# The order of maxima, scaled pieces and half tiles in the V stage of a transformer layer on eight cores

**Profiler page.** One profiled execution on the slowest core, in us unless ns is written; L12 is line 12 of the kernel. 1 busy time (PEld: TensorE's weight loads), 2 busy tenths in 40 slices (PEclk: granted clock), 3 DMA queues, 4 the chain that ended last, 5 costly groups with the idle time before them and its releaser, 6 DMA issues.

```text
span 5166.1 us, 60205 instructions; the slowest of 8 cores (5145.8 to 5166.1 us)
## 1 busy us (share of the span) xinstructions
PE 4921.4 (95%) x22620; PEld 2224.1 (43%) x22620; DVE 1694.2 (33%) x2160; ACT 1200.0 (23%) x1816; POOL 702.2 (14%) x840
## 2 busy tenths in 40 slices
PE   4899799999979999999999999999999999989997
PEld 1344344444434444444444444444444444434443
DVE  5544323554533267820123231012322102232102
ACT  4422244333323322210012221011222001221100
POOL 1000010121112152301111000111100011110011
PEclk9999899999989999999999999999999999999998
DMA  6587676788864876521264111126411113611111
GB/s 191 155 235 220 172 213 193 230 244 252 239 227 168 268 264 207 183 71 41 72 232 171 56 39 49 41 100 219 167 44 39 49 37 113 196 51 39 50 36 43
DMA packets 244415, 725.39 MB, mean 140 GB/s; under 512 B 22944, under 2 KB 88480, under 8 KB 207264
## 3 DMA queue, kind: packets, MB, share of 16 engines
q1 hardware_dynamic: 102048, 448.87, 27.1%
q0 software_dynamic: 56064, 205.55, 13.0%
q10 hardware_dynamic: 86016, 67.13, 4.0%
HBM read 616.60 MB, written 104.86 MB: 140 GB/s over the span
## 4 chain that ended last, share of the span: by engine, by line
PE 86%; DMA 7%; DVE 4%; ACT 1%; issue 1%; POOL 0%; SPq 0%; ACTq 0%; DVEq 0%; POOLq 0%
PE pb L1288 34%; PE pb L1289 34%; PE pb L1250 7%; PE pb L1252 7%; DMA af<-wqk 3%; PE pb L1216 2%; PE pb L1218 2%; DMA af<-wpr 1%; DMA af<-wfc 1%; DVE st L905 1%; DMA ah<-vd 1%; ACT af L522 0%; DVE ah L810 0%; DVE st L799 0%; DMA af<-wv 0%
## 5 line engine op out<-in xcount | busy, mean ns | idle before, releaser
L1288 PE MATMUL pb<-ah,a 128*128 128x512 f16 x5120 | 1942.2, 379 | 11.3 <-DVE ah L1059 9.7
L1289 PE MATMUL pb<-ah,a 128*128 128x512 f16 x5120 | 1942.2, 379 | 0.0
L1288 PE MATMUL pb<-ah,ah 128*128 128x512 f16 x3072 | 1168.8, 380 | 45.8 <-DMA ah<-kd 33.4
L1289 PE MATMUL pb<-ah,ah 128*128 128x512 f16 x3072 | 1168.6, 380 | 0.0
L1250 PE MATMUL pb<-ah,ah 128*128 128x512 f16 x2048 | 779.5, 381 | 8.7 <-DVE ah L918 8.7
L1252 PE MATMUL pb<-ah,ah 128*128 128x512 f16 x2048 | 779.3, 380 | 0.0
L1288 PEld LDWEIGHTS pb<-ah,a 128*128 128x128 fp8e4 x5120 | 501.4, 98 | 619.0 <-issue 17.2
L1289 PEld LDWEIGHTS pb<-ah,a 128*128 128x128 fp8e4 x5120 | 501.3, 98 | 605.8 <-issue 3.9
L1288 PEld LDWEIGHTS pb<-ah,ah 128*128 128x128 f16 x3072 | 301.4, 98 | 414.8 <-issue 55.8
L1289 PEld LDWEIGHTS pb<-ah,ah 128*128 128x128 f16 x3072 | 301.4, 98 | 365.9 <-issue 6.9
L1216 PE MATMUL pb<-ah,ah 128*128 128x512 f16 x1024 | 393.1, 384 | 16.9 <-DVE ah L810 10.2
(11 more groups left out here) (146 smaller groups left out, 3096.9 us busy)
## 6 DMA issues: line engine op xcount, KB each, us to landing
af<-wfc POOLq DMA_DIRECT2D x160, 512.0 KB, 6.2
af<-wpr POOLq DMA_DIRECT2D x160, 512.0 KB, 5.5
ah<-kd SPq DMA_DIRECT2D x64, 1024.0 KB, 6.1
ah<-vd SPq DMA_DIRECT2D x64, 1024.0 KB, 5.8
ah<-wod SPq DMA_DIRECT2D x64, 1024.0 KB, 5.9
a<-qfc SPq DMA_DIRECT2D x160, 256.0 KB, 2.6
a<-qpr SPq DMA_DIRECT2D x64, 640.0 KB, 4.0
af<-wqk SPq DMA_DIRECT2D x64, 512.0 KB, 5.6
```

Source lines behind the costliest of these rows:

```text
L1288: e.matmul(bk, stat(k, m, c, 0), moving(k, c, 0), start=c == 0, stop=False)
L1289: mm = e.matmul(bk, stat(k, m, c, 1), moving(k, c, 1), start=False, stop=c == nchunk - 1)
```

**Old kernel.**

| | before |
|---|---|
| time, median of 3 runs (lowest, highest) | 5200.54 us (5171.27, 5263.8) |
| the profiled execution's own time | 5167.94 us |
| its span, slowest core (all cores) | 5166.1 us (5145.8 to 5166.1) |
| PE busy | 4921.4 us (95%) |
| DVE, ACT, POOL busy | 33%, 23%, 14% of the span |
| matmuls of the V stage (L1216 and L1218) | 2 x 1024 |
| matmuls of the Q and K stage (L1250 and L1252) | 2 x 2048 |

**Computes.**

```python
qkv = jnp.einsum('bsh,oh->bso', hidden_states, w_qkv) + b_qkv
q, k, v = jnp.split(qkv, 3, axis=-1)
scores = jnp.einsum('bqh,bkh->bqk', q, k) / scaling
probs = jax.nn.softmax(scores, axis=-1)
context = jnp.einsum('bqk,bkh->bqh', probs, v)
out = jnp.einsum('bsh,oh->bso', context, w_out) + b_out
...
x = _layernorm(x + attn(x)); x = _layernorm(x + ffn(x))
# ffn: h = square(relu(x @ tern(w_fc).T)); h @ tern(w_proj).T
```

**Patch.** In the first X block 12 chunks get staging buffers of their own; eight of them lie in the upper part of the weight ring, so ring entries 10 to 15 of the first block wait for `x_2`. ScalarE scales twelve chunks, and the last four between the first four weight pieces. VectorE takes the w_v maxima among the first five remainders, the maxima of the second X block behind the first weight scale, those of the third before the remainders of the second block, and those of the fourth between them. The transposes for these maxima sit at other places of TensorE's stream. Tiles 4 to 7 of w_v are handled between the remainders of the third and fourth X block (`pre_half`), five tiles (8 to 12) behind them in the first block, then 12, 12 and 11 where it was 5, 12, 12 and 15. The w_out work moves back by one step of 128: the transpose from step 4 to step 5 of each eight, `gather` from 5 to 6, the rounded piece from 6 to 7, and the remainder (`o_rest`) from 7 to the first of the next eight.

```diff
@@ -44,7 +44,7 @@
 VST = [200704, 202752, 204800, 206848]
-XST = [131072 + 2048 * i for i in range(4)]
+XST = [131072 + 2048 * i for i in range(4)] + [RING + 20480 + 2048 * i for i in range(8)]
 WP = [184320, 139264]
@@ -189,16 +189,19 @@
-    PRE = {}
-    for _t in range(4, 9):
-        PRE[(0, _t + 3)] = [_t]
-    for _t in range(9, 21):
-        PRE[(1, _t - 9)] = [_t]
-    for _t in range(21, 33):
-        PRE[(2, _t - 21)] = [_t]
-    for _j in range(12):
-        PRE[(3, _j)] = list(range(33 + _j * 15 // 12, 33 + (_j + 1) * 15 // 12))
-    PREDONE = [10, 34, 58]
+    PRE = {(0, 0): [4, 5, 6, 7]}
+    for _t in range(8, 13):
+        PRE[(0, _t - 1)] = [_t]
+    for _t in range(13, 25):
+        PRE[(1, _t - 13)] = [_t]
+    for _t in range(25, 37):
+        PRE[(2, _t - 25)] = [_t]
+    for _t in range(37, 48):
+        PRE[(3, _t - 37)] = [_t]
+    PREDONE = [18, 42, 66]
+
+    def xst(n):
+        return bf(XST[n if n < 12 else n % 4], 512)
@@ -290,7 +293,7 @@
                         e.wait_ge(sm["vw_p"], 12)
-                    elif j == 0:
+                    elif j == 0 and ob > 0:
                         e.wait_ge(sm["vw_v"], 16 * ob - 4)
@@ -414,7 +417,7 @@
         for q in range(128):
-            if q % 8 == 0 and q > 0:
+            if q % 8 == 1 and q > 1:
                 wo_store(q // 8 - 1)
@@ -510,17 +513,20 @@
             e.wait_ge(sm["x_s"], n + 1)
-            e.activation(xp(b, hc, 0), bf(XST[n % 4], 512), AF.Copy, scale=R64).then_inc(sm["x_1"], 1)
+            e.activation(xp(b, hc, 0), xst(n), AF.Copy, scale=R64).then_inc(sm["x_1"], 1)
+
+        def x_stage(n):
+            b, hc = n // 16, n % 16
+            if n >= 12:
+                e.wait_ge(sm["x_2"], n - 11 if n < 16 else n - 3)
+                e.wait_ge(sm["x_1"], n - 11 if n < 16 else n - 3)
+            e.activation(xst(n), xone(b, hc), AF.Identity, scale=col(SXB + b)).then_inc(sm["x_s"], 1)
...
                 n = b * 16 + hc
-                if n >= 4:
-                    e.wait_ge(sm["x_2"], n - 3)
-                    e.wait_ge(sm["x_1"], n - 3)
-                e.activation(bf(XST[n % 4], 512), xone(b, hc), AF.Identity,
-                             scale=col(SXB + b)).then_inc(sm["x_s"], 1)
+                x_stage(n)
                 if hc > 0:
@@ -549,7 +555,12 @@
-        x_block(0)
+        e.wait_ge(sm["rdy_s"], 1)
+        for n in range(12):
+            x_stage(n)
+            if n > 0:
+                x_piece(n - 1)
+        x_piece(11)
         for r in range(4):
@@ -558,8 +569,13 @@
             e.wait_ge(sm["vw_s"], n + 1)
+            if n >= 10:
+                e.wait_ge(sm["x_2"], n - 5)
             e.activation(ring(n, 0), wraw_v(n // 4)[:, (n % 4) * 512:(n % 4 + 1) * 512], AF.Copy,
                          scale=C63).then_inc(sm["vw_a"], 1)
+            if n < 4:
+                x_stage(12 + n)
+                x_piece(12 + n)
         x_block(1)
@@ -634,7 +650,7 @@
                     store(n - 2)
-                if i % 8 == 6:
+                if i % 8 == 7:
                     t = i // 8
@@ -793,12 +809,26 @@
-        def x_abs(b):
-            for i in range(4):
-                e.wait_ge(sm["l_x%d" % (b * 4 + i)], 16)
-                ch(e.tensor_reduce(col(XMC + 16 * b + 4 * i, 4), xraw(b, i), axis=AX.X, op=AL.max,
-                                   apply_absolute_value=True))
+        def x_abs(b, i):
+            e.wait_ge(sm["l_x%d" % (b * 4 + i)], 16)
+            ch(e.tensor_reduce(col(XMC + 16 * b + 4 * i, 4), xraw(b, i), axis=AX.X, op=AL.max,
+                               apply_absolute_value=True))
+
+        def x_max(b):
             return e.tensor_reduce(col(MXX + b), col(XMC + 16 * b, 16), axis=AX.X, op=AL.max)
+
+        def pre_half(t, h):
+            m = 2 * (t - 4) + h
+            e.wait_ge(sm["l_p%d" % h], 16 * (t - 3))
+            e.tensor_reduce(col(HPC + m), bf(PA + 4096 * h, 1024), axis=AX.X, op=AL.max,
+                            apply_absolute_value=True).then_inc(sm["ppd"], 1)
+            if h == 1 and t in (7, 11, 15):
+                e.wait_ge(sm["ppd"], 2 * (t - 3))
+                e.tensor_reduce(col(MXV + (t - 7) // 4), col(HPC + 2 * (t - 7), 8), axis=AX.X,
+                                op=AL.max).then_inc(sm["rdy_w"], 1)
+            if h == 1 and t == 47:
+                e.wait_ge(sm["ppd"], 88)
+                e.tensor_reduce(col(MXQ), col(HPC + 24, 64), axis=AX.X, op=AL.max).then_inc(sm["rdy_w"], 1)
@@ -807,7 +837,7 @@
             e.wait_ge(sm["x_1"], n + 1)
-            e.scalar_tensor_tensor(xp(b, hc, 1), xp(b, hc, 0), -63.0, bf(XST[n % 4], 512), op0=AL.mult,
+            e.scalar_tensor_tensor(xp(b, hc, 1), xp(b, hc, 0), -63.0, xst(n), op0=AL.mult,
                                    op1=AL.add).then_inc(sm["x_2"], 1)
@@ -824,28 +854,42 @@
-        x_abs(0).then_inc(sm["rdy_x"], 1)
+        for i in range(4):
+            x_abs(0, i)
+        x_max(0).then_inc(sm["rdy_x"], 1)
         gather(1, GXX, 0, AL.max)
         x_scale(0, 1).then_inc(sm["rdy_s"], 1)
-        for hc in range(16):
-            x_rest(0, hc)
-            if hc % 4 == 3:
-                r = hc // 4
-                e.wait_ge(sm["l_w%d" % r], 16)
-                ch(e.tensor_reduce(col(PPC + r), wraw_v(r), axis=AX.X, op=AL.max, apply_absolute_value=True))
+        x_rest(0, 0)
+        x_rest(0, 1)
+        for r in range(4):
+            e.wait_ge(sm["l_w%d" % r], 16)
+            ch(e.tensor_reduce(col(PPC + r), wraw_v(r), axis=AX.X, op=AL.max, apply_absolute_value=True))
+            if r < 3:
+                x_rest(0, 2 + r)
         e.tensor_reduce(col(MXW), col(PPC, 4), axis=AX.X, op=AL.max).then_inc(sm["rdy_w"], 1)
...
         e.tensor_scalar(col(SWV63), col(SWV), C63, None, op0=AL.mult).then_inc(sm["rdy_v"], 1)
-        x_abs(1).then_inc(sm["rdy_x"], 1)
+        x_rest(0, 5)
+        for i in range(4):
+            x_abs(1, i)
+        x_max(1).then_inc(sm["rdy_x"], 1)
+        for hc in range(6, 10):
+            x_rest(0, hc)
         gather(3, GXX + 1, 3, AL.max)
         x_scale(1, 1).then_inc(sm["rdy_s"], 1)
+        for hc in range(10, 16):
+            x_rest(0, hc)
+        for i in range(4):
+            x_abs(2, i)
+        ch(x_max(2))
         for hc in range(16):
             x_rest(1, hc)
-        ch(x_abs(2))
-        x_abs(3).then_inc(sm["rdy_x"], 1)
+            if hc % 4 == 2:
+                x_abs(3, hc // 4)
+        x_max(3).then_inc(sm["rdy_x"], 1)
         gather(4, GXX + 2, 0, AL.max)
@@ -856,10 +900,14 @@
             x_rest(2, hc)
+            if hc % 4 == 3:
+                pre_half(4 + hc // 8, (hc // 4) % 2)
         for n in range(4, 7):
...
             x_rest(3, hc)
+            if hc % 4 == 3:
+                pre_half(6 + hc // 8, (hc // 4) % 2)
         ch(e.tensor_scalar(col(UV), col(SX), col(SWV), R64, op0=AL.mult, op1=AL.mult))
@@ -900,18 +948,7 @@
                     for h in range(2):
-                        m = 2 * (t - 4) + h
-                        e.wait_ge(sm["l_p%d" % h], 16 * (t - 3))
-                        e.tensor_reduce(col(HPC + m), bf(PA + 4096 * h, 1024), axis=AX.X, op=AL.max,
-                                        apply_absolute_value=True).then_inc(sm["ppd"], 1)
-                    if t in (7, 11, 15):
-                        e.wait_ge(sm["ppd"], 2 * (t - 3))
-                        e.tensor_reduce(col(MXV + (t - 7) // 4), col(HPC + 2 * (t - 7), 8), axis=AX.X,
-                                        op=AL.max).then_inc(sm["rdy_w"], 1)
-                    if t == 47:
-                        e.wait_ge(sm["ppd"], 88)
-                        e.tensor_reduce(col(MXQ), col(HPC + 24, 64), axis=AX.X,
-                                        op=AL.max).then_inc(sm["rdy_w"], 1)
+                        pre_half(t, h)
@@ -935,6 +972,13 @@
             e.wait_ge(sm["t_r"], i + 1)
+
+        def o_rest(t):
+            e.wait_ge(sm["o_1"], t + 1)
+            e.scalar_tensor_tensor(pair(WOP)[:, :, 1, :],
+                                   bf(WOR, 2048).rearrange("p (h o) -> p h o", h=16),
+                                   col(SWO + t), pair(WOP)[:, :, 0, :], op0=AL.mult,
+                                   op1=AL.subtract).then_inc(sm["o_2"], 1)
@@ -958,7 +1002,7 @@
                                     apply_absolute_value=True).then_inc(sm["o_m"], 1)
-                if i % 8 == 5:
+                if i % 8 == 6:
                     gather(ar_idx(("O", t)), WOG + t, t % 2, AL.max)
@@ -966,12 +1010,8 @@
                                     op0=AL.mult).then_inc(sm["rdy_o"], 1)
-                if i % 8 == 7:
-                    e.wait_ge(sm["o_1"], t + 1)
-                    e.scalar_tensor_tensor(pair(WOP)[:, :, 1, :],
-                                           bf(WOR, 2048).rearrange("p (h o) -> p h o", h=16),
-                                           col(SWO + t), pair(WOP)[:, :, 0, :], op0=AL.mult,
-                                           op1=AL.subtract).then_inc(sm["o_2"], 1)
```

(14 more changed lines are left out.)

**After the run.** New time over old: 0.9888, so faster.

| | before | changed |
|---|---|---|
| time, median | 5185.91 us (4 runs, 5167.38 to 5263.8) | 5119.67 us (4 runs, 5113.83 to 5279.08) |
| the profiled execution's own time | 5167.94 us | 5116.21 us |
| its spans over the cores | 5145.8 to 5166.1 us | 5099.8 to 5114.4 us |
| mean of the eight spans | 5155.8 us | 5107.8 us |

The ratio of changed to before is 0.9888, with an interval of 0.9857 to 0.9918: 1.1% faster, some 58 us of the first median. The ratio compares runs in which no die was slowed by a lower clock; the changed run of 5279.08 us, in which four cores had a granted clock of 0.95 and the others 0.99, is not among them.

A forecast was written before the change was run, and what follows sets the result against it. TensorE, busy 95% of the span, was taken as the bound, so only its waits count. Terms 24 + 26 + 10 - 2 + 6 gave 64 us; less 64 to 80, it predicted 5115 us, between 5082 and 5165.

The forecast's parts named there:

- no step over 2%: Whole kernel: chance 0.88 of a time within 2%, 0.10 of faster by over 2%, 0.02 of slower by over 2%.
- 64 to 80: Whole kernel: the microseconds taken off to reach 5115 us, given a profiled 5167.94 us and a median of 5200.54.
- X maxima before TensorE runs dry: V stage, last two X blocks: maxima ready before TensorE runs dry; of 24.8 us of waits some 4 stay, 21 gained.
- Nothing gained by the earlier start: Start of V: products start about 9 us earlier, but VectorE then paces the second X block; nothing counted.
- Half tiles of the first block: First V block: the 14.7 us wait goes, about 12 us return as a new wait before the second block.
- Half tiles of the fourth block: Fourth V block: 11 tiles instead of 15, four times 7 is 28, bounded by the 27.4 us wait; 26 gained.
- w_out one step later: w_out maxima: one step more slack gains 10 of 12.5 us; the last remainder behind the last step costs 2.
- Fewer restarts at a low clock: TensorE: fewer restarts at a low granted clock give about 6 us.

**Why the prediction was right where it was, and where it was not.**

**The main cause.** The kernel became 1.1% faster (ratio 0.9888, 0.9857 to 0.9918) because TensorE, busy for 95% of the span, lost fewer microseconds waiting for maxima that VectorE takes; 42.2 of the 47.8 us gained up to attention (means of eight cores) lie in the V stage. That stage ended at 581.0 us before and at 538.8 as changed. With the half tiles put back alone it ended at 562.6 us (the four cores with the full clock), and the waits for half tiles, 13.9 and 29.0 us, were there again: the order of the X maxima alone is worth 18.4 us, and the half tiles, added to it, 23.8. With the order of the X maxima put back alone it ended at 559.6, and the waits for the X maxima and the first remainders, 8.9 and 10.2 us, were there again: the half tiles alone are worth at least 21.4 us, a lower bound since TensorE's clock was 0.81 for much of the first block in that run. So each part is a gain of its own on waits of its own. How far they overlap in the first block isn't measured. The w_out steps are the third part, 4.7 us net where they were put back alone.

**The number.** Predicted were 5115 us (5082 to 5165) and no step over 2%; measured 5119.67. That it is so close is in part luck. The terms summed to 64 us and the means of the spans fell by 48.0; the forecast didn't start from the profiled 5167.94 us, which less 64 is 5104, but from a point some 11 us above it. It also speaks of "64 to 80", and no term stands behind the 80.

**X maxima before TensorE runs dry: right in effect, the wait sized too small.** The forecast was that of the 24.8 us of waits ahead of the third X block some 4 stay, 21 gained. In the changed kernel 2.7 us stay for the maxima and 4.7 to 6.4 over the cores for the first remainder, 8.1 as a mean. The last maxima were gathered 20.1 us sooner (120.7 to 100.6), and TensorE started the third X block 20.1 us sooner (130.8 to 110.7).

**Nothing gained by the earlier start: right.** The wait for the first weights fell from 26.4 to 18.0 us, but ScalarE then stood 8.8 us at the second X block while VectorE took four maxima of 2.3 us, and TensorE still came 4.9 us early to the first remainder of the third block on that core. With these and the next four maxima cut to a quarter of their elements (0.7 us each) ScalarE's wait was 2.4 us, and the last X maxima came 5.9 us sooner, so VectorE paces that block.

**Half tiles of the first block: right.** The 14.7 us for the maximum of tiles 4 to 7 went, and a new wait for the next weights came, forecast 12, measured 8.6 to 11.2 over the cores, 10.0 as a mean. Net 24 was forecast for the first block; TensorE started the second block of V 24.4 us sooner (210.9 to 186.5). The fourth block's first reduction came only 22.4 us sooner. With the half tiles put back alone, the old wait was there again (13.9 us) and the new one was gone.

**Half tiles of the fourth block: the wait is the right one, the size too large.** Forecast was four tiles of 7 us less, 26 of the 27.4 us gained. Measured were 19.9, and 4.8 to 12.4 us of the wait stayed. The step that failed is that the eleven tiles left would keep their pace. The fifteen tiles of before took 101.5 us (mean of eight cores, first start to last end) and the first eleven of them 75.3, so the last four were worth 26.2, as forecast. But the eleven of the changed kernel took 82.0, 6.7 us more. With the half tiles put back alone the first eleven took 74.7 again, so the slowdown comes with their new places; with the order of the X maxima put back and the new places kept the eleven took 77.4. The 512 KB loads landed in 6.2 us, where they took 5.6 before (core 4, medians), with eight w_fc loads (feed-forward weights that GpSimd reads ahead into other buffers) beside them in both. When these w_fc loads were taken out of the block, the loads landed in 4.9 us, the eleven tiles took 68.5, and the wait was gone on every core. So other transfers are part of a tile's price, but they were there before too: why the eleven tiles became slower stays open.

**w_out one step later: right in sign, a little large in size.** Forecast was 10 gained of 12.5, and 2 lost behind the last step. The 12.5 is the worst core's; over the cores the wait was 8.2 and became 1.4. Q and K took 893.0 us where they took 901.7, 8.7 less: 6.8 of waits, and 2.0 of TensorE's busy time, with fewer matmuls at half clock behind fewer waits. The wait at the entry to attention rose from 32.1 to 35.2, 3.1 more. Net 5.6 where 8 was forecast. The changed kernel's chain of waits on core 4 shows the order at that entry: eviction, rounded piece, remainder, store (start us, us, what).

```profile
1433.91 0.76 ACT pb L641
...
1435.35 2.01 ACT ah L661
1437.45 2.36 DVE ah L978
...
1440.34 4.65 DMA wod<-ah
```

Here L661, ScalarE's rounded piece of w_out, starts behind the last step's eviction (L641), where it used to be one step ahead; L978 is VectorE's remainder. With the steps put back alone, on the four cores that had the full clock all through, Q and K took 898.4 us (890.2 as changed, 898.8 before) and the entry 31.6 (35.2 as changed, 32.0 before). So both effects are those of the steps, 4.7 us net on these cores.

**Fewer restarts at a low clock, 6 us: about 1.** The term had no working behind it. TensorE does the same matmuls in both kernels, so what half clock costs shows in its busy time. Up to attention that was 1345.3 us before and 1344.0 as changed (means of eight cores), 1.3 less: 2.0 less in Q and K, and 0.7 more in the V stage. There the new wait of 8.6 us ahead of the second block ends in a start at half clock (0.50 from 188 to 192 us on core 4; matmuls of 0.63 us, otherwise 0.38) as the old ones did. These microseconds are already inside the stages' gains.

The sum was 64 us, and the means of the spans give 48.0: 24 + 26 + 10 - 2 + 6 became 22.4 + 19.9 + 8.7 - 3.1, with the last term inside the others.

**What to carry to other kernels.**

- When a stream of small loads with two buffers gates a maximum, taking tiles out of it doesn't promise the time of those tiles: four of fifteen were worth 26.2 us by the rows of before, but the eleven left took 82.0 us where they had taken 75.3. What else is loaded is part of the price: without the w_fc loads beside them the same eleven took 68.5.
- A wait row of the slowest core bounds what that core can gain; a term that every core shares should be read as a mean over the cores. Here 12.5 us on one was 8.2 on average.
- Work moved ahead of a wait on an in-order engine is only free while that engine isn't the one that paces the next stage. Four maxima of 2.3 us in a row cost the next engine 8.8 us; whether spreading them would help was not tried.

**What the runs showed of the hardware.**

The profiles of all five experiments show TensorE's granted clock near 0.81 for 160 to 230 us of the V stage on most cores (with the w_out steps put back, two cores had it for the whole stage; with the half tiles put back, four cores did not have it at all). It comes without a gap in TensorE's work too, and lies between the two levels of 0.50 and 1.00 that waits and restarts show. With the w_fc loads taken out of the fourth block it was not one stretch for all: cores 0 and 1 had 0.81 from 60 us to about 215, cores 4 and 5 from about 120, and cores 2, 3, 6 and 7 from about 190, with 0.81 over all of 200 to 300 us (each core by its own start).

The windows of cores 0 and 2 there, in this order (stretch, its length, busy us and instructions by engine, granted clock, share of the DMA engines, GB/s):

```profile
60.00:110.00 50.00, 47.80 (x184) 19.75 (x181) 41.48 (x44) 28.06 (x50) 12.00 (x9) 0.81 0.44 137
...
200.00:300.00 100.00, 100.00 (x454) 44.87 (x453) 39.67 (x45) 20.19 (x34) 4.80 (x10) 0.97 0.80 226
```

```profile
60.00:110.00 50.00, 40.63 (x180) 17.42 (x179) 41.98 (x45) 30.93 (x54) 11.11 (x8) 0.97 0.45 138
...
200.00:300.00 100.00, 100.00 (x384) 41.62 (x382) 38.11 (x40) 18.77 (x33) 4.23 (x8) 0.81 0.74 213
```

In a window of 100 us in which TensorE is busy throughout, core 2 does 384 matmuls and core 0 454. The profiles of the kernel before and of the changed kernel show no such stretch.
